# Attention with float32 probabilities in four slots, and a memory gate computed from projected weights

### What is the reference?

```python
# attention (self and cross)
p = jax.nn.softmax(scores.astype(jnp.float32), axis=-1).astype(q.dtype)
return jnp.einsum('bhqk,bhkd->bhqd', p, v)
...
# memory block
memory_proj = jnp.einsum('bme,de->bmd', memory, W_mem)
scores = jnp.einsum('bnd,bmd->bnm', hidden_states, memory_proj) / jnp.sqrt(jnp.float32(D))
attn = jax.nn.softmax(scores, axis=-1)
memory_context = jnp.einsum('bnm,bmd->bnd', attn, memory_proj)
gate_input = jnp.concatenate([hidden_states, memory_context], axis=-1)
gate = jax.nn.sigmoid(jnp.einsum('bnf,df->bnd', gate_input, W_gate) + b_gate)
fused = hidden_states + gate * memory_context
return _rmsnorm(fused, norm_w)
```

### Which lines change?

In half A, the exponential also writes each head's sum, DVE takes the reciprocal, POOL multiplies the probabilities by it, PE transposes them, DVE copies them as float32, and after all four units sixteen float32 products write the transposed context at once (the values are held padded with zeros to 32 columns per head), so the context needs no transpose. A fourth slot lies over the storage of the down weights, the norm weights and part of the memory weights; the down weights are loaded after the last row's cross attention. In the memory block, G = projected memory times the gate weights' second half is computed once per block and row; the gate is the hidden state times the first half, plus the bias in float32, plus the normalised probabilities times G. The string of steps is another one throughout; half B keeps three slots. The diff, cut to its core (`+` new, `-` old):

```diff
-LAGS = {"S": 0, "T": 1, "V": 2, "N": 3}
-SLOTS = 3
-PAIRED = ("self",)
-
-POOL_SETUP, DVE_SETUP, SMALL = 6 + 3 * 2 * SLOTS, 16, 4
+SLOTS = {"A": 4, "F": 2, "B": 3}
+PAIRED = ("self", "media")
+
+POOL_SETUP, SMALL = 7 + 2 * SLOTS["A"], 2
...
+    def fills(s, n):
         if s == "S" and a in PAIRED:
-            return step(f"{a}.S{n}", [f"{a}.score.{n + k}" for k in range(2) if n % 2 == 0], [f"{a}.score.{n}"])
-        if s == "S":
-            return step(f"{a}.S{n}", [f"{a}.score.{n}"])
-        if s == "T":
-            return step(f"{a}.T{n}", [f"{a}.pT.{n}"])
-        if s == "V":
-            return step(f"{a}.V{n}", [f"{a}.pv.{n}"], [])
-        return step(f"{a}.N{n}", [], [f"{a}.pv.{n}"])
-    return [stage(s, n - lag) for n in range(UNITS + LAGS["N"]) for s, lag in LAGS.items() if 0 <= n - lag < UNITS]
-
-
-def media_steps():
-
-
-    of = {"S": lambda n: ([f"media.score.{n + k}" for k in range(2) if n % 2 == 0], [f"media.score.{n}"]),
-          "R": lambda n: ([], []),
-          "T": lambda n: ([f"media.pT.{n}"], [f"media.pT.{n}"]),
-          "V": lambda p: ([f"media.pv.{p}"], [f"media.pv.{p}"])}
-    return [step(f"media.{s}", *of[s[0]](int(s[1]))) for s in "S0 S1 R0 R1 T0 T1 S2 V0 S3 R2 R3 T2 T3 V1".split()]
+            return [f"{a}.score.{n + k}" for k in range(2) if n % 2 == 0], [f"{a}.score.{n}"]
+        return {"S": [f"{a}.score.{n}"], "R": [], "T": [f"{a}.pT.{n}"], "V": [f"{a}.pv.{n}"]}[s], None
+    order = "S0 S1 R0 R1 T0 T1 S2 V0 S3 R2 R3 T2 T3 V1" if a == "media" else "S0 S1 R0 R1 T0 T1 S2 S3 R2 R3 T2 T3 V0"
+    return [step(f"{a}.{s}", *fills(s[0], int(s[1]))) for s in order.split()]
...
-    return [step(f"{m}.mp", [f"{m}.mpT", f"{m}.mp"]), step(f"{m}.x", [f"{m}.xT"]), step(f"{m}.s", [f"{m}.score"], []),
-            step(f"{m}.e", [], [f"{m}.score"]), step(f"{m}.p", [f"{m}.pT"]), step(f"{m}.c", [f"{m}.mc"]),
-            step(f"{m}.t", [f"{m}.mcT"]), step(f"{m}.g", [f"{m}.gate"]), step(f"{m}.f"), step(f"{m}.q"), step(f"{m}.n")]
+
+
+    return [step(f"{m}.mp", [f"{m}.mpT", f"{m}.mp"]), step(f"{m}.G", [f"{m}.G"]), step(f"{m}.x", [f"{m}.xT"]),
+            step(f"{m}.s", [f"{m}.score"], []), step(f"{m}.a", [f"{m}.gate"], []), step(f"{m}.e", [], [f"{m}.score"]),
+            step(f"{m}.p", [f"{m}.pT"]), step(f"{m}.c", [f"{m}.mc"], []), step(f"{m}.g", [], [f"{m}.gate"]),
+            step(f"{m}.f", [], [f"{m}.mc"]), step(f"{m}.q"), step(f"{m}.n")]
...
+        self.pT_rest = one[:].rearrange("p (u n) -> p u n", u=2)
...
+        slots.append(Slot(sb, 3, (over_down[:, 0:1024], sb("g2_3", [P, 1024]), over_norm[:, 0:256], sb("keo_3", [P, 512])[:],
+                                  over_norm[:, 256:512], w_ring_3[:, 1024:2048], w_ring_3[:, 2048:2432],
+                                  over_down[:, 1024:2048], over_down[:, 2048:3072])))
...
+            sp.wait_ge(zeroed, 16 * TILES)
+            wait_filled(sp, Place(plan, B - 1, "A"), "cross.pv.0")
             for e, n in enumerate("vl"):
                 w = t[f"L0_xattn_{n}_down"]
                 get("down", w_down[:, 0:FFC - 1, e, :], chunks(w[0:(FFC - 1) * P, :]))
                 get("down", w_down[0:FFL, FFC - 1, e, :], w[(FFC - 1) * P:FF, :])
...
-                if what == "media" and n[0] == "R":
-                    u = int(n[1])
-                    pool.wait_ge(ready[w.slot]["rec"], w.at(UNITS, u + 1))
+                if what in ATT and n[0] == "R":
+                    u, (half_, turn, per, _) = int(n[1]), ATT[what]
+                    pool.wait_ge(ready[w.slot][f"rec_{half_}"], w.at(per * UNITS, turn * UNITS + u + 1))
                     p_ = m.pr[:, u % 2, :].rearrange("p (h k) -> p h k", h=4)
                     nc.gpsimd.tensor_tensor(p_, p_, m.rec[:, u % 2, :].unsqueeze(2).broadcast_to([P, 4, P]), ALU.mult)\
-                        .then_inc(ready[w.slot]["normed"], 1)
+                        .then_inc(ready[w.slot][f"normed_{half_}"], 1)
...
+            def values(v, b, d):
+
+                k = 32 // d
+                return nc.scalar.activation(v.rearrange("p (a e) (y d) -> p a (e y) d", e=k, y=k)[:, :, 0:k * k:k + 1, :],
+                                            b.rearrange("p (a e d) -> p a e d", e=k, d=d), copy)
...
-                if stage == "T" and a != "media":
-                    b = wait_filled(act, w, f"{a}.pT.{n}")
-                    if n >= 2:
-                        wait_filled(act, w, f"{a}.pv.{n - 2}")
-                    nc.scalar.copy(m.pT_hi[:, n % 2, :], b[:, :]).then_inc(sig[f"hi_{half}"], 1)
+                if stage == "V" and a != "media":
+                    c = 2 if a == "self" else 1
+                    evacuate(w, f"{a}.pv.0", m.oT[:, 0:c, :].rearrange("p c t -> p (c t)"), lambda b: b[:, 0:c * T])
...
-                        kw = {"accum_out": m.psum[:, n % 2, h:h + 1]} if a == "media" else {}
                         i = nc.scalar.activation(m.pr[:, n % 2, h * P:(h + 1) * P], b[:, h * P:(h + 1) * P], exp,
-                                                 bias=m.mx[:, n % 3, h:h + 1], **kw)
+                                                 bias=m.mx[:, n % 3, h:h + 1], accum_out=m.psum[:, n % 2, h:h + 1])
...
-                    nc.vector.tensor_copy(m.pT[:, n % 2, :], b[:, :]).then_inc(gone(w, f"media.pT.{n}"), 1)
-                if stage == "T" and a != "media":
-
-                    b = bank[w.bank(f"{a}.pT.{n}")]
-                    dve.wait_ge(sig[f"hi_{half}"], w.at(per * UNITS, turn * UNITS + n + 1))
-                    nc.vector.tensor_tensor(m.pT_lo[:, n % 2, :], b[:, :], m.pT_hi[:, n % 2, :], ALU.subtract)\
-                        .then_inc(gone(w, f"{a}.pT.{n}"), 1)
-                if stage == "N":
-                    u = n
-                    if a == "self" and u == 0 and w.turn:
-                        dve.wait_ge(scattered[w.slot], w.at(16, 0))
-
-                    b = wait_filled(dve, w, f"{a}.pv.{u}")
-                    o = m.sums[:, u % 2, :, 0:width + 1]
-                    link(nc.vector.tensor_reduce(
-                        o, b[:, 0:12 * (width + 1)].rearrange("p (h s d) -> p h d s", h=4, s=3), AX.X, ALU.add))
-                    r = m.rec[:, u % 2, :]
-                    link(nc.vector.reciprocal(r, o[:, :, width]))
-                    num, den = o[:, :, 0:width], r.unsqueeze(2).broadcast_to([P, 4, width])
-                    if a == "cross":
-                        to = m.on_a[:, u * 4 * DC:(u + 1) * 4 * DC].rearrange("p (h d) -> p h d", h=4)
-                    else:
-                        num = num.rearrange("p (a b) d -> p a b d", a=2)
-                        den = den.rearrange("p (a b) d -> p a b d", a=2)
-                        to = m.on_a.rearrange("p (a g e d) -> p a g e d", a=2, g=4, e=2)[:, :, u]
-                    nc.vector.tensor_tensor(to, num, den, ALU.mult).then_inc(gone(w, f"{a}.pv.{u}"), 1)
+                    to = m.pT if n < 2 or a == "media" else m.pT_rest
+                    nc.vector.tensor_copy(to[:, n % 2, :], b[:, :]).then_inc(gone(w, f"{a}.pT.{n}"), 1)
...
+                if what == "p":
+                    wait_evacuated(dve, w, f"{mb}.score")
+                    link(nc.vector.reciprocal(m.mmx[:, 3:4], m.mmx[:, 2:3]))
+                    nc.vector.tensor_scalar(m.mpr, m.mpr, m.mmx[:, 3:4], None, ALU.mult).then_inc(sig["divided"], 1)
+                if what == "f":
+
                     b = wait_filled(dve, w, f"{mb}.mc")
-                    link(nc.vector.reciprocal(m.mmx[:, 3:4], m.mmx[:, 2:3]))
-                    nc.vector.tensor_scalar(m.mc, b[:, 0:H], m.mmx[:, 3:4], None, ALU.mult).then_inc(gone(w, f"{mb}.mc"), 1)
-                if what == "f":
-
                     wait_evacuated(dve, w, f"{mb}.gate")
-                    link(nc.vector.scalar_tensor_tensor(m.gth, m.gth, 1.0, m.mc, ALU.add, ALU.mult))
+                    nc.vector.scalar_tensor_tensor(m.gth, m.gth, 1.0, b[:, 0:H], ALU.add, ALU.mult).then_inc(gone(w, f"{mb}.mc"), 1)
+                    wait_evacuated(dve, w, f"{mb}.mc")
                     nc.vector.scalar_tensor_tensor(m.fus, m.gth, 0.5, xr, ALU.mult, ALU.add).then_inc(sig["fused"], 1)
...
-                    b = fill(w, f"{a}.pv.{n}", f"{a}.pT.{n}")
+
+
+                    b = fill(w, f"{a}.pv.0", *(f"{a}.pT.{u}" for u in range(UNITS)))
                     for h in range(4):
-                        hi, lo = (part[:, n % 2, h * P:(h + 1) * P] for part in (m.pT_hi, m.pT_lo))
-                        v = values(w, a, n, h)
-                        o = b[:, h * 3 * (width + 1):(h + 1) * 3 * (width + 1)]
-                        for k, p_ in enumerate((hi, lo)):
-                            i = mm(o, p_, v.rearrange("p s d -> p (s d)"), start=k == 0, stop=k == 1)
-                    done(w, i, f"{a}.pv.{n}")
+                        for u in range(UNITS):
+                            c, v = (h // 2, m.v_self[:, h // 2 * 8 + 2 * u + h % 2, :]) if a == "self" else \
+                                (0, m.v_cross[:, 4 * u + h, :])
```

(153 more changed lines are left out.)

135 lines of the change are left out of this document (52 added, 83 removed).

### What does the profiler show before the change?

The page is one execution under the profiler, slowest core; times in us unless marked ns, Lnnn a source line. Parts: engine busy times, 40 slices in busy tenths (PEclk is TensorE's granted clock), DMA queues, the critical chain, the costliest instruction groups (busy, mean ns, idle before and its releaser), DMA issues.

```text
span 680.6 us, 10622 instructions
## 1 busy us (share of the span) xinstructions
PE 576.0 (85%) x3738; PEld 426.4 (63%) x3738; DVE 350.1 (51%) x868; ACT 326.4 (48%) x1064; POOL 101.1 (15%) x214
## 2 busy tenths in 40 slices
PE   3986867868978867599999489999999989999895
PEld 1655545645655546366666368787878768779673
DVE  2676977877596774322223254344264363552323
ACT  2556838583575844122222247452463545624533
POOL 2300111111001001100000123211131032221201
PEclk9997869899797977799999699999999999999999
DMA  8900000000000410101013300000000000000000
GB/s 283 306 0 1 1 9 0 9 9 1 8 1 9 140 63 8 32 9 38 25 39 112 112 0 2 1 1 17 1 16 15 1 18 1 1 16 2 0 1 24
DMA packets 17634, 22.73 MB, mean 33 GB/s; under 512 B 2120, under 2 KB 14895, under 8 KB 17455
## 3 DMA queue, kind: packets, MB, share of 16 engines
q1 hardware_dynamic: 16126, 18.21, 8.2%
q0 software_dynamic: 768, 2.10, 1.0%
q10 hardware_dynamic: 688, 1.73, 0.7%
HBM read 17.58 MB, written 4.46 MB: 32 GB/s over the span
## 4 chain that ended last, share of the span: by engine, by line
PE 67%; DVE 13%; ACT 9%; issue 6%; DMA 2%; POOL 2%; POOLq 0%; ACTq 0%; DVEq 0%; SPq 0%
PE bank L1092 28%; PE bank L1100 11%; PE bank L1083 10%; PE bank L1216 6%; PE bank L1229 3%; ACT pr L642 3%; PE bank L1127 3%; DVE pT L853 2%; PE bank L1159 2%; DVE mx L834 2%; PE bank L1134 1%; PE bank L1109 1%; DMA tt_i<-in_types_T 1%; ACT pT L633 1%; ACT g L652 1%
## 5 line engine op out<-in xcount | busy, mean ns | idle before, releaser
L1092 PE MATMUL bank<-w_ring,g 128*128 128x256 f32 (+1 forms) x544 | 154.3, 434 | 4.8 <-ACT g L606 2.4
L642 ACT ACTIVATE pr<-bank,mx 128x128 f32<-128x128 f32 x384 | 118.2, 385 | 33.3 <-DVE mx L834 33.1
L1092 PEld LDWEIGHTS bank<-w_ring,g 128*128 128x128 f32 x544 | 103.1, 196 | 42.2 <-issue 32.0
L606 ACT ACTIVATE g<-bank 128x256 f32<-128x256 f32 (+2 forms) x136 | 56.3, 430 | 117.8 <-PE bank L1083 73.3
L1083 PE MATMUL bank<-cst,pr 128*128 128x128 f32 (+1 forms) x438 | 70.9, 294 | 11.4 <-ACT pr L642 9.4
L834 DVE TENSOR_REDUCE mx<-bank 128x4 f32<-128x512 f32 x96 | 63.6, 683 | 32.9 <-PE bank L1134 21.7
L1083 PE MATMUL bank<-cst,g 128*128 128x128 f32 (+1 forms) x248 | 50.1, 309 | 33.4 <-DVE g L906 11.3
L1083 PEld LDWEIGHTS bank<-cst,pr 128*128 128x128 f32 (+1 forms) x438 | 52.9, 149 | 25.5 <-issue 15.1
L1083 PEld LDWEIGHTS bank<-cst,g 128*128 128x128 f32 (+1 forms) x248 | 31.1, 150 | 50.6 <-issue 32.8
L1100 PE MATMUL bank<-g,w_ring 128*128 128x128 f32 x512 | 60.8, 276 | 1.2 <-ACT g L652 1.0
L556 POOL TENSOR_SCALAR vare<-var 128x1 f32<-128x1 f32 x56 | 11.0, 197 | 340.1 <-ACT g L621 267.9
(11 more groups left out here) (154 smaller groups left out, 816.3 us busy)
## 6 DMA issues: line engine op xcount, KB each, us to landing
w_ring<-in_L_xattn_W SPq DMA_DIRECT2D x2, 1024.0 KB, 9.0
sorted_x<-w_ring SPq DMA_DIRECT2D x9, 128.0 KB, 2.5
pT<-sorted_x SPq DMA_DIRECT2D x9, 128.0 KB, 2.1
sorted_y<-pr SPq DMA_DIRECT2D x9, 128.0 KB, 1.7
x<-in_x SPq DMA_DIRECT2D x8, 128.0 KB, 4.5
w_ring<-in_L_xattn_W_gate SPq DMA_DIRECT2D x2, 512.0 KB, 4.8
w_ring<-in_L_xattn_Wkv SPq DMA_DIRECT2D x1, 1024.0 KB, 8.5
w_ring<-in_L_xattn_Wq SPq DMA_DIRECT2D x1, 1024.0 KB, 4.9
```

The costliest lines, as they stand in the source:

```text
L606: nc.scalar.activation(to, of(b), func, **kw).then_inc(gone(w, name), 1)
L642: i = nc.scalar.activation(m.pr[:, n % 2, h * P:(h + 1) * P], b[:, h * P:(h + 1) * P], exp, bias=m.mx[:, n % 3, h:h + 1], **kw)
L1092: i = mm(b[:, 0:width], stationary, moving, start=k == 0, stop=k == len(pairs) - 1)
```

### What were the times without the change?

| what | value |
|---|---|
| median of 3 runs | 683.93 us (683.76 to 684.49) |
| the profiled execution's own time | 682.49 us |
| its span in the trace | 680.6 us |
| busy: PE, DVE, ACT, POOL | 576.0, 350.1, 326.4, 101.1 us |
| mean granted TensorE clock | 0.935 |
| chain that ended last, by engine | PE 67%, DVE 13%, ACT 9%, issue 6% |
| one memory block in half B: two transposes of its context, its bias product | 0.44 us, 0.28 us |

### What happened to the run time?

Change in run time: -5.0%.

The changed kernel takes 651.73 us (median), before 683.98 us in the same comparison: a ratio of 0.9497, 95% interval 0.943 to 0.9563. Of its four executions one (655.2 us) counts as slow, and the ratio is taken without it. The profiled execution has a span of 650.1 us (before 680.6).

A forecast was written before the change was run, and what follows sets the result against it. Half A was taken as bound by a row's chain of hand-overs, half B by PE's work. The terms 684 - 40 + 8 - 3 + 2 gave 651, called 648 us for possible extra clock, 8 times in 10 between 628 and 670.

The forecast's parts named there:

- The fourth slot and the lighter engines: Half A: four rows sharing the engines in place of three, with DVE over 40 us lighter, take 40 us off.
- Half B would lose 8 us to added products and win back 3: Half B: added float32 products cost 0.5 us per block, 8 us for sixteen; shorter stalls and last row's end return about 3.
- a PE without slack: Half B: PE, busy 96.26 of 100 us, was taken as full, so added products cost their length, 8 us.
- The late down weights: Behind half A: loading the down weights late may cost 1 to 3 us, entered in the sum as 2.
- a little clock: Whole kernel: the denser PE may also get more clock, so the sum of 651 us was called 648.
- The route to slower: Half A: the longer POOL route and paired order cancel the fourth slot, half B's extra products remain: 690 us; slower 0.09.

### Why was the prediction right in its sum and wrong in its steps?

**The main cause** of the measured 32 us is half A, which ends at 247.7 us instead of 279.6: 31.9 us earlier, by the trace. Both of its parts contribute. With orders laid out by one procedure, half A took 310.5 us with the old attention in three slots, 284.1 us with the new attention in three, and 260.8 us with the new attention in four: 26.4 us for the lighter attention and 23.2 us for the slot. The medians of the same runs, less what the tiles and half B took in their traces, give about 29 and 17 us. The procedure's order is 31 us worse than the order that the kernel before came with, and 13 us worse than the changed kernel's. So how the 31.9 us divide between the attention, the slot and the order string, which is another one throughout, was not measured.

**The fourth slot and the lighter engines would take 40 us off half A.** Both acted in the direction forecast, but the term was a quarter too large: 31.9 us came. The prediction divided a row's latency among four rows in place of three and stopped at PE's busy time of the kernel before; it counted a clock gain only as a late allowance. Of the 31.9 us, 18.1 are idle time of PE and 13.8 its busy time, which fell from 213.9 to 200.1 us while the granted clock rose from 0.88 to 0.94 (a mean over stretches at 1.2 and at 2.4 GHz). Records of one shape became shorter: the ninety-six of 128x512 took 51.4 us before and 46.3 us after. For the slot alone the runs show another route than the prediction's, faster work and not fewer waits: the same PE instructions were busy for 221.4 us at a granted clock of 0.82 with three slots and for 199.5 us at 0.90 with four, while PE's idle time was 62.6 and 61.4 us. That is not the traced executions alone, as the clock over the whole program was 0.904 to 0.930 in ten executions with three slots and 0.937 to 0.944 in four with four. The Trainium skill, "TensorE: Matmul & The Clock Gate", section "What's actually happening", says that the engine's default is the throttled level and activity lifts it. No run here shows what raised the clock: PE was busy for 78% of half A at the clock of 0.82 and for 76% at 0.90.

**Half B would lose 8 us to added products and win back 3.** This step failed in its sign: half B became 8.4 us shorter. With the memory block's change alone on the kernel before (with the new order in the tiles and half B) the whole kernel took 675.2 us against 683.3. Half B took 290.5 to 292.6 us in all five traces with the new block as changed, against 301.0 and 303.5 us in two with the old block and its order. The cost of the work was about right: PE's busy time in half B rose from 274.1 to 279.7 us, and three rows' G went into the tiles, 3.1 us more. The gain was mis-sized: the prediction saw that the gate's first half would run ahead of the softmax and gave 3 us to shorter stalls, but PE's idle time fell by 13.9 us, from 26.9 to 13.0. What failed was "a PE without slack", read from one stretch with 96% busy. Before, 4.5 us of PE's waits in half B were for the softmax of the memory block and 4.8 us for the scaling and the copies of its context; after, 0.5 us is left of both. Two features of the new block can do this: the gate's first half and the bias, three products per block, fill PE's wait for the softmax, and behind the softmax two products are left in place of one product, two transposes and four products. With the three products put back behind the softmax in the changed kernel and the order string kept, PE's idle time in half B was 27.0 us again, 6.8 us of it in waits for the normalised probabilities, and the time 676.4 us. So their place matters in this order. How the 8.4 us divide between their place, the hand-overs that are gone and the new order was not measured. The rule "more work on the busiest engine costs its length" was applied to work that came with a gap to fill.

**The late down weights would cost 1 to 3 us.** The tiles lost 9.8 us, and by another load than the one named. The down weights are issued at 243.6 us, before the last scatter, and PE does not wait for them in the tiles. The weights of the memory block and the norm weights, whose storage the fourth slot also uses, stood ahead of the first tile loads; with the tile loads put first the tiles took 102.9 us instead of 109.7 and the kernel 645.6 us. The remaining 3 us can be placed by the traces, without a run of their own: from the first to the last product of the tiles there are 86.7 us with the loads first and 82.0 us before. In the kernel before, PE did the memory's projections in its waits at both ends of the tiles; now they stand between the tiles' products, with G of three rows.

**The sum.** Forecast: -40, +5, +2 and a little clock, 648 us. Measured by the trace: -31.9, -8.4, +9.8, together -30.5 us of span. The forecast holds because an overrated half A and a misjudged transition are cancelled by a half B with the wrong sign; that the total came so close is luck.

**The route to slower** (the longer way over POOL eats the slot's gain, 690 us) did not come. POOL is busy for 102.1 us of the 247.7, and the new attention in three slots alone already ended half A 26.4 us earlier than the old one in the same layout.

### What carries over to other kernels?

An engine that is 96% busy in one stretch can have more waits outside it (here 26.9 us over half B): when a change adds work to it, ask first whether the work can be issued before the operand that everything waits for, since such work can fill a wait and the change can come out shorter. When a kernel is short of rows in flight, look for storage that is idle in that stretch, but follow what its proper owner now loads late, and in which order it stands in the queue's list. Give the steps of a sum their own stretches of the trace afterwards; a total that fits can hide three terms that do not.

### What did the runs show of the hardware that was not expected?

Sixteen float32 products with 32 output rows each, spread over the four quarters of the output's partitions, took 1.08 us in the changed kernel:

```profile
242.42 1.08 PE L1113 MATMUL bank<-w_down,v 128*32 128x128 f32 x32 [0.88 <-DVE w_down L832]
```

Sixteen products with 128 output rows and the same moving size took 3.81 us in half B of the kernel before, so the narrow ones run 3.5 times as fast:

```profile
657.65 3.81 PE L1100 MATMUL bank<-g,w_ring 128*128 128x128 f32 x32
```

The Trainium skill, "TensorEngine Tiling (Array Packing)", section "Theoretical Speedup", gives up to 4 times for a dimension of at most 32; the trace agrees, for float32 operands too.

The time of identical programs follows the clock in some of these kernels. The changed kernel took 645.5, 651.4, 652.1 and 655.2 us at granted clocks of 0.955, 0.943, 0.942 and 0.940, and its variant with three slots between 677.3 us at 0.930 and 686.4 us at 0.906. The kernel before stayed between 681.4 and 684.9 us over all comparisons, at 0.933 to 0.941, with no such order. What sets the clock from one execution to the next was not tried.
